# Expert and projection matmuls that read and write their columns in 16-byte lines, every fourth line in turn

### Which function is being tuned?

```python
def reference(x, w_qkva, gamma, router_w, w0, w1, wo):
    x = x + attn(layernorm(x), w_qkva, gamma)
    return x + ffn(layernorm(x), router_w, w0, w1, wo)

def attn(x, w_qkva, gamma):
    h = rmsnorm(x) * gamma
    q, kv, a = split(einsum('bnd,ed->bne', h, w_qkva), 3)   # w_qkva: 768 x 256
    y = scan over n of  y = sigmoid(a) * y + kv
    return q * y

def ffn(x, router_w, w0, w1, wo):                 # 8 groups of 1024 tokens, 8 experts
    dispatch, combine = top2 gating with capacity 256 per group and expert
    e = einsum('GSEC,GSM->EGCM', dispatch, x)      # 8 experts x 2048 slots x 256
    hidden = gelu(einsum('EGCM,EMH->EGCH', e, w0)) * einsum('EGCM,EMH->EGCH', e, w1)   # H = 1368
    return einsum('EGCM,GSEC->GSM', einsum('EGCH,EHM->EGCM', hidden, wo), combine)
```

### What was edited?

A helper `lines` views the 512 (or 256) columns of an access as lines of four float32 (16 bytes) and walks through lines 0, 4, 8, ..., then 1, 5, 9, ..., then 2, 6, ..., then 3, 7, ... . Projection, up and down matmuls read their moving operand in that order and write their PSUM columns in the same order, so every result column stays where it was. The tiles xThi and xTlo each lie in an area that is 512 bytes longer than before and start 464 bytes past the offset that they had. The up matmuls of the last chunk use 128 weight columns in place of 88; the 40 further result rows are not read.

```diff
--- before.py
+++ after.py
@@ -85,6 +85,11 @@
 
     def end(self):
         assert self.n == self.per, (self.n, self.per)
+
+
+def lines(ap):
+
+    return ap.rearrange("p (i q c) -> p q i c", q=4, c=4)
 
 
 def build(nc, x_in, w_qkva, gamma_in, router_in, w0_in, w1_in, wo_in, out):
@@ -111,6 +116,7 @@
     XSLOTS = 3
     XG = TILES * D
     LEAD = -(FJ * ROW) % P
+    AHEAD = 12
     assert (G, KD, TILES, FT, T, FJ) == (8, 2, 8, 4, 512, 4) and E * 16 <= P
 
     slots = nc.dram_tensor("slots", [NSLOT + 2 * S, ROW], F32, kind="Internal").ap()
@@ -129,8 +135,15 @@
         assert ROWS2 >= XG
         rows = sb("rows", [P, 2, TILES, ROW])
         xn = sb("xn", [P, HT, D])
-        xThi = sb("xThi", [P, 2, KD, T], F32R)
-        xTlo = sb("xTlo", [P, 2, KD, T], F32R)
+        def ahead(name):
+
+            sb(name + "_lead", [P, P - AHEAD - 4])
+            tile = sb(name, [P, 2 * KD * T + 8], F32R)[:, 4:4 + 2 * KD * T]
+            sb(name + "_tail", [P, AHEAD - 4])
+            return tile.rearrange("p (b k t) -> p b k t", b=2, k=KD)
+
+        xThi = ahead("xThi")
+        xTlo = ahead("xTlo")
         wThi = sb("wThi", [P, KD, 3 * D], F32R)
         wTlo = sb("wTlo", [P, KD, 3 * D], F32R)
         sig = sb("sig", [P, KD, T])
@@ -1044,7 +1057,8 @@
                     cols = slice((which * KD + ch) * P, (which * KD + ch + 1) * P)
                     for m, (wp, xp) in enumerate(PARTS):
                         for k in range(KD):
-                            last = pe.matmul(dst[:, :], (wThi, wTlo)[wp][:, k, cols], (xThi, xTlo)[xp][:, h, k, :],
+                            last = pe.matmul(lines(dst[:, :]), (wThi, wTlo)[wp][:, k, cols],
+                                             lines((xThi, xTlo)[xp][:, h, k, :]),
                                              start=m == 0 and k == 0, stop=m == 2 and k == KD - 1)
                     last.then_inc(done, 1)
 
@@ -1166,7 +1180,6 @@
 
             def up_chunk(e, t, hc):
 
-                n = P if hc < HC - 1 else HLAST
                 c = HC * t + hc
                 if t == 0:
 
@@ -1180,8 +1193,8 @@
                     for m, (wp, xp) in enumerate(PARTS):
                         for k in range(KD):
                             at = (w * KD + k) * P
-                            last = pe.matmul(up[hc % 2][w][0:n, :], (whi, wlo)[wp][:, hc, at:at + n],
-                                             (xThi, xTlo)[xp][:, t % 2, k, :],
+                            last = pe.matmul(lines(up[hc % 2][w][:, :]), (whi, wlo)[wp][:, hc, at:at + P],
+                                             lines((xThi, xTlo)[xp][:, t % 2, k, :]),
                                              start=m == 0 and k == 0, stop=m == 2 and k == KD - 1)
                     last.then_inc(done, 1)
 
@@ -1196,9 +1209,9 @@
                 for j in range(FJ):
                     for m, (wp, xp) in enumerate(PARTS):
 
-                        last = pe.matmul(yb[j // 2][:, (j % 2) * D:(j % 2 + 1) * D],
+                        last = pe.matmul(lines(yb[j // 2][:, (j % 2) * D:(j % 2 + 1) * D]),
                                          (hhi, hlo)[xp][0:n, hc % 3, j * P:(j + 1) * P],
-                                         (whi, wlo)[wp][0:n, hc, 2 * KD * P:WCOL],
+                                         lines((whi, wlo)[wp][0:n, hc, 2 * KD * P:WCOL]),
                                          start=hc == 0 and m == 0 and j % 2 == 0,
                                          stop=hc == HC - 1 and m == 2, skip_group_check=True)
                 last.then_inc(down, 1)
```

### What did one profiled run look like?

One profiled execution on the slowest core, in us unless ns is written; L12 is line 12 of the kernel. 1 busy time (PEld: TensorE's weight loads), 2 busy tenths in 40 slices (PEclk: granted clock), 3 DMA queues, 4 the chain that ended last, 5 costly groups with the idle time before them and its releaser, 6 DMA issues.

```text
span 1848.8 us, 28176 instructions
## 1 busy us (share of the span) xinstructions
PE 1763.6 (95%) x10284; PEld 1535.3 (83%) x10284; DVE 832.7 (45%) x1672; ACT 720.3 (39%) x1242; POOL 395.5 (21%) x309
## 2 busy tenths in 40 slices
PE   5998987999999999999999999999999999999995
PEld 4777876888888888888888888888888888888884
DVE  4887864333533353335333543344334433353331
ACT  4655543333533343334333443344333433343331
POOL 3366656311111110111111111111111111111111
PEclk9988986999999999999999999999999999999998
DMA  9346533211511141115111411142113211232222
GB/s 305 125 168 223 174 104 119 56 22 19 110 19 23 23 113 20 24 24 115 24 24 24 109 30 24 24 94 45 24 24 83 56 24 24 62 76 58 80 58 57
DMA packets 113038, 129.76 MB, mean 70 GB/s; under 512 B 14553, under 2 KB 100505, under 8 KB 112793
## 3 DMA queue, kind: packets, MB, share of 16 engines
q1 hardware_dynamic: 88344, 94.21, 17.0%
q0 software_dynamic: 24576, 33.83, 10.9%
HBM read 68.23 MB, written 68.16 MB: 74 GB/s over the span
## 4 chain that ended last, share of the span: by engine, by line
PE 84%; POOL 5%; DVE 3%; issue 3%; ACT 2%; DMA 2%; SPq 0%; ACTq 0%; DVEq 0%; POOLq 0%
PE bank L1183 53%; PE bank L1199 26%; POOL slots L546 3%; PE bank L1047 2%; PE bank L1122 2%; DMA slots<-rows,sloti 1%; POOL pw L529 1%; DVE y L808 1%; DVE wlo L997 0%; ACT rows L636 0%; ACT xn L620 0%; DMA router<-in_L_ffn_router_w 0%; POOL sums L597 0%; PE bank L1092 0%; DVE st L829 0%
## 5 line engine op out<-in xcount | busy, mean ns | idle before, releaser
L1008 DVE TENSOR_TENSOR y<-bank,sig 128x512 f32<-128x512 f32 (+1 forms) x352 | 243.1, 690 | 626.8 <-PE bank L1183 625.9
L597 POOL DMA_INDIRECT sums<-xring x128 | 207.2, 1619 | 1293.1 <-ACT xring L749 1180.3
L1183 PE MATMUL bank<-xThi,whi 128*128 128x512 f32 (+1 forms) x1408 | 442.3, 396 | 11.6 <-issue 7.2
L1183 PE MATMUL bank<-xThi,wlo 128*128 128x512 f32 (+1 forms) x1408 | 440.8, 395 | 0.0
L1183 PE MATMUL bank<-xTlo,whi 128*128 128x512 f32 (+1 forms) x1408 | 440.4, 394 | 0.0
L735 ACT ACTIVATE hhi<-y 128x512 fp32r<-128x512 f32 (+1 forms) x352 | 222.3, 632 | 546.3 <-DVE y L1008 546.3
L1199 PE MATMUL bank<-whi,hhi 128*128 128x256 f32 (+1 forms) x1408 | 399.5, 284 | 0.0
L1199 PE MATMUL bank<-wlo,hhi 128*128 128x256 f32 (+1 forms) x1408 | 398.2, 283 | 0.0
L1199 PE MATMUL bank<-whi,hlo 128*128 128x256 f32 (+1 forms) x1408 | 398.1, 283 | 0.0
L1011 DVE TENSOR_TENSOR hlo<-y,hhi 128x512 fp32r<-128x512 f32 (+1 forms) x352 | 243.7, 692 | 246.0 <-ACT hhi L735 246.0
L729 ACT ACTIVATE sig<-bank 128x512 f32<-128x512 f32 (+1 forms) x352 | 210.4, 598 | 305.2 <-PE bank L1183 305.0
(11 more groups left out here) (109 smaller groups left out, 1087.8 us busy)
## 6 DMA issues: line engine op xcount, KB each, us to landing
stage<-in_L_ffn_w_kernel SPq DMA_DIRECT2D x160, 128.0 KB, 2.9
slots<-fill SPq DMA_DIRECT2D x32, 520.0 KB, 5.5
xring<-slots SPq DMA_DIRECT2D x32, 520.0 KB, 3.6
stage<-in_L_ffn_wo_kernel SPq DMA_DIRECT2D x80, 128.0 KB, 2.9
xring<-in_L_attn_x SPq DMA_DIRECT2D x16, 512.0 KB, 3.9
sums<-xring SPq DMA_DIRECT2D x16, 512.0 KB, 3.4
slots<-rows,sloti POOLq DMA_INDIRECT x128, 3.2
sums<-xring POOLq DMA_INDIRECT x128, 3.8
```

Of the source, the lines that this page charges most:

```text
L597: pool.indirect_dma_start(sums[:, :], bass.IndirectOffsetOnAxis(idx, 0), ysb[:, t % 2, j, :], None, compute_op=ALU.add).then_inc(added, 16)
L1008: dve.tensor_tensor(hf[0:n, hc % 2, :], up[hc % 2][1][0:n, :], gel[0:n, hc % 2, :], ALU.mult).then_inc(mul_done, 1)
L1183: last = pe.matmul(up[hc % 2][w][0:n, :], (whi, wlo)[wp][:, hc, at:at + n], (xThi, xTlo)[xp][:, t % 2, k, :], start=m == 0 and k == 0, sto ...
```

### How fast was the old version?

| | |
|---|---|
| time, median of 3 runs | 1849.88 us (1849.41 to 1851.17) |
| the profiled execution: its own time, and its span | 1850.78 us, 1848.8 us |
| PE busy | 1763.6 us (95%) |
| PEld busy | 1535.3 us (83%) |
| DVE, ACT, POOL busy | 832.7, 720.3, 395.5 us |
| mean granted clock of TensorE | 0.968 |

### What was expected?

TensorE's pace between matmul starts was taken as the bound; removing about 45 us of at most 106 us surplus from 1850 us gave 1805 us, with projection adding a few us at most; range 1755 to 1865 us.

### Did it help?

The kernel now needs 3.1% less time.

The changed kernel takes 1791.46 us (median of 8 runs), the kernel before 1849.84 us on the same chips: ratio 0.9693, 95% interval 0.9678 to 0.9707, faster by 58.4 us. The prediction was 1805 us.

The account below looks back on a forecast made before the run.

Parts of the forecast that it names:

- The bound: Expert stage: TensorE's own pace bounds, busy 396 of 400 us; only time from one matmul's start to the next counts.
- The ceiling: Expert stage's up and down matmuls: surplus over one column per clock, 0.30 us per chunk, 106 us over 352 chunks.
- the share: Part of the expert-stage surplus that the new order removes: a little under half, about 45 us.
- The few microseconds allowed for the projection: The 576 projection matmuls, in a stage of chained waits, add a few us of gain at most.
- The rival of a fixed cost: Up and down matmuls: surplus is a fixed cost of changing weights, nothing moves, 1850 us; chance of same 0.13.
- The rival that writes in lines are slow: Up and down PSUM writes: one clock per line jump, 338 us over 4224 pairs, 2190 us; any slowing about one in four.
- The picture of the mechanism: Expert-stage matmuls: moving and weight reads disturb each other by where they lie; new order and offset can alter the surplus.

### Why the prediction came near, and what it had wrong

**The main cause.** The 58 us come from the order in which TensorE reads its moving columns, together with where the x tiles lie. With the PSUM writes put back into plain order and only the reads in 16-byte lines the kernel took 1792.07 us; with the writes in lines and the reads plain it took 1864.66 us. With lines but the x tiles at their old offset it took 1814.96 us, with the new offset but plain order 1866.07 us. So the order alone gives 1.8%, the offset alone costs 1.0%, and together they give 3.1%: the offset helps only with the new order.

**The bound was right.** The prediction held that only the distance between starts of TensorE's matmuls counts. It fell from 229.5 to 221.3 ns for up and from 119.4 to 113.9 ns for down, and the waits did not get shorter: the idle time ahead of the up matmuls is 13.5 us after and 11.7 us before.

**The ceiling held, the share was too small.** The prediction put at most 106 us of surplus over one column per clock in the 352 chunks, and took a little under half, 45 us. Measured were 0.16 us per chunk, 56 us by the two timelines; by the mean distances it is 12 x 8.2 ns for up and 12 x 5.5 ns for down in each chunk, 35 and 23 us. Summed over every start of the expert stage, with the stretched groups, up gave 33.5 us and down 19.8 us, together 53 us; the longer waits account for about 2 us of the difference. That the forecast of 1805 us came within 14 us of the time is in part luck: the share was a judgement with no row behind it, and it was given to the order alone. The order alone gave some 32 us (1847.05 to 1814.96); most of the rest of the 58 us came only with the offset, for which the prediction had no term of its own.

**The stage ahead.** The few microseconds allowed for the projection fit: the first up matmul starts at 299.4 us in place of 304.0. Two more kernels with the old first stage (only the weight loads of the expert stage were cut) started it at 303.1 and 305.7 us, and two more whose projection reads in lines at the new offset at 300.3 and 301.5 us. The gain is not far from the spread, though: two kernels that read in lines at the old offset started it at 305.0 and 301.8 us.

**The rival of a fixed cost did not come, but a part may be one.** It said that the surplus is a fixed cost of changing weights and nothing moves, 1850 us. Up and down both got faster, so at least the part that went is no fixed cost. Over one column per clock at 2.4 GHz, 213.3 and 106.7 ns, the changed kernel still has 8.0 ns left in each up and 7.2 ns in each down matmul; what that is no run shows.

**The rival that writes in lines are slow did not come.** It was forecast with 2190 us, a clock for each jump. Reads with jumps were faster, and writes with jumps cost nothing: 1792.07 us with plain writes against 1791.46 with writes in lines, and 1866.07 against 1864.66 us with plain reads. The Trainium skill ("PSUM — Partial Sum Buffer", Specifications) says that any non-contiguous pattern slows matmuls significantly; for pieces of four float32, 64 bytes apart, these four times show no such slowing, and the measurement decides.

**The picture of the mechanism fits down and not up.** The prediction guessed that moving reads and weight reads disturb each other. For the down matmuls (256 columns) the runs fit it: with the weight loads cut from 128 to 4 columns and the plain order kept, their distance fell from 119.4 to 113.4 ns, while the first down chunk of each tile, which kept its full loads in that run, stayed at 118.7 ns; lines with full loads reach 113.9 ns, and with cut loads 112.8. So the load of 128 columns goes with 6 ns per matmul in plain order and with 1 ns in lines. The cut also made 4 result rows in place of 128; that the reads and not these writes cost the 6 ns is likely, since lines win them back with all 128 rows written, but not shown by itself. The Trainium skill ("TensorE: Matmul & The Clock Gate", Step-by-step: what each phase is for) says that loading the next weights does not steal SBUF read bandwidth from the running matmul; here plain order shows a loss of 6 ns per matmul that goes away either with the cut load or with the order.

For the up matmuls (512 columns) the same picture fails. With loads of 32 columns and of 4 columns, plain order was at 231.0 and 231.1 ns, no faster than the 229.5 ns with full loads. So weight reads beside them are not what makes the surplus of the up matmuls in plain order: with one line of 16 bytes left to read per load it was still there. The chunk with 88 columns (232 ns) had already hinted that less to load does not help. Other engines and transfers do not explain it either: taking only those during which the traces show VectorE, ScalarE, GpSimd and the core's DMA transfers all idle, the mean distance is 228.7 ns before and 219.9 ns after.

**What stays open.** What the up reads stall against. The distance between the tiles has a part in it: with lines, x tiles at the old offset, and instead the weights and the hidden tiles moved by 48 bytes, up went from 225.3 to 222.8 ns (221.3 with the x tiles moved) and the time from 1814.96 to 1796.16 us. In the second half of a chunk's up matmuls the match is full, 220.1 and 220.0 ns against 223.7 without either move. But with nearly no weight reads the plain order stays at 231 ns, and lines get slower, 226.5 ns. A moving stream that stalls by itself, depending on its start and its address, would fit the first and not fully the second. No run here took the load away altogether, and none tried other offsets or another number of lines. The 88 weight columns of the last chunk were not tried alone; by the timeline before, they cost 2.79 - 2.75 = 0.04 us in each of 32 tiles, about 1 us.

### What carries over to other kernels?

Where TensorE is nearly always busy, as here (396 of 400 us), compare the distance between starts with columns over clock. Here a surplus of about the same nanoseconds for 256 and 512 columns could be cut by about half, although almost no wait stood in the profile. The order of the moving reads and the place of the tiles against each other belong together and have to be measured together, since the same offset cost 1.0% with one order and gave about 1.3% with the other. The matching write order in PSUM was free here, so results stay in place.

### What did the runs show of the hardware that was not expected?

The commonest distance of the up matmuls is 226 to 227 ns before and 220 ns after; that of the down matmuls is 120 ns before and 113 to 114 ns after. At the 2.4 GHz level 512 and 256 columns are 213.3 and 106.7 ns, so these commonest distances have a surplus of 13.3 ns before and of about 6.7 ns after, for both shapes: close to eight and four times 1.67 ns, the time of four columns, one line of 16 bytes. In these two kernels the steady surplus thus goes by the matmul and not by its columns; that it comes in whole lines is a reading of these numbers and was not tested. With the new offset and plain order the up matmuls have no such pace: their commonest distances spread from 232 to 236 ns.

The profile's duration of a weight load grows with its columns on top of a fixed part: 188 ns for 128, 154 for 88, 108 for 32 and 85 for 4, about 0.83 ns per column. A shorter load brought the up matmuls no gain.
